# Gate and up products one group earlier, a split in three pieces, and five score banks at the end

### Which function is being tuned?

```python
x = L0_attn_hidden_states                      # (4, 1024, 128) float32
xn = layernorm(x)
# attention: 16 heads of 8, 4 key/value heads, rotary q and k, softmax over 1024 keys, output projection + bo
# SwiGLU, hidden size 384, integer weights times 1/127:
h = silu(xn @ wg.T) * (xn @ wu.T)
x = x + attention(xn) + h @ wd.T
```

### What does the change do?

Each gate and up product is made one group earlier than before: those of group 0 in the front part, ahead of the wait for `qa_loaded` and in the three banks of the first max units, with six copies on ACT there and three `hidden` calls on POOL; those of group g + 1 at steps 3, 4, 6, 7, 10 and 11 of group g. The down products go from steps 10 and 11 to steps 1 and 2, and the last group has no gate and up products. POOL's splitting of batches 1 to 3 (`split_later`), done in one piece in groups 0, 1 and 2, is cut into three pieces between other work of groups 0, 2 and 4, and the additions of `bo` go ahead of batch 0's split. From step 4 of the last group on, the scores go round in five banks and the jobs in two.

```diff
@@ -58,6 +58,8 @@
 Q_ROWS = P - HD * KV
 PROJECTED = (1, 0, 2, 3)
+
+LATER_IN = {0: 1, 2: 2, 4: 3}
 assert len(PROJECTED) == B
@@ -68,8 +70,10 @@
 MAX, GATE, UP, DOWN, NEG_T, CTX, STAGE, PROJ = "max", "gate", "up", "down", "neg_T", "ctx", "stage", "proj"
 CTX_END, STAGE_END = "ctx_end", "stage_end"
-JOB_AT = {1: (GATE, 0), 2: (UP, 0), 3: (GATE, 1), 4: (UP, 1), 5: (NEG_T, 1), 6: (GATE, 2), 7: (UP, 2), 8: (CTX, 0),
-          10: (DOWN, 0), 11: (DOWN, 1), 13: (NEG_T, 0), 16: (CTX, 1)}
+JOB_AT = {1: (DOWN, 0), 2: (DOWN, 1), 3: (GATE, 0), 4: (UP, 0), 5: (NEG_T, 1), 6: (GATE, 1), 7: (UP, 1), 8: (CTX, 0),
+          10: (GATE, 2), 11: (UP, 2), 13: (NEG_T, 0), 16: (CTX, 1)}
+
+FOR_NEXT = ((GATE, 0), (UP, 0), (GATE, 1), (UP, 1), (GATE, 2), (UP, 2), (NEG_T, 0))
 MIDDLE = (GATE, UP, DOWN, PROJ)
@@ -96,7 +100,7 @@
 def step_order(g, s):
     units = [(MAX, n) for n in range(PER * s + LEAD, PER * (s + 1) + LEAD) if g < NG - 1 or n < AU]
-    jobs = [JOB_AT[s]] if s in JOB_AT and (g < NG - 1 or JOB_AT[s] != (NEG_T, 0)) else []
+    jobs = [JOB_AT[s]] if s in JOB_AT and (g < NG - 1 or JOB_AT[s] not in FOR_NEXT) else []
     jobs += [OUT_AT[g][s]] if g in OUT_AT and s in OUT_AT[g] else []
     n = ahead(jobs)
     return units[:n] + jobs + units[n:]
@@ -123,14 +127,35 @@
     return h, (1, 0, 3, 2)[r % G], r // (2 * G), r // G % 2
-def score_bank(u):
-
+
+LAST = (AU - LEAD) // PER - 1
+TAIL_U = G * (LAST + 2)
+
+
+def ring_bank(slot):
+
+    tail = ring_slots(NG - 1) + sum(len(step_order(NG - 1, s)) for s in range(1, LAST + 1))
+    return S_BANKS + ((slot if slot < tail else tail + (slot - tail) % 2) + PER) % RING
+
+
+def slot_before(g, slot):
+
+    base = ring_slots(g)
+    return max(v for v in range(slot - RING, slot) if ring_bank(base + v) == ring_bank(base + slot))
+
+
+def score_bank(g, u):
+    if g == NG - 1 and u >= TAIL_U:
+        n = ring_slots(g) + sum(len(step_order(g, s)) for s in range(1, LAST + 1))
+        return (TAIL_U % S_BANKS, ring_bank(n - 2), ring_bank(n - 1), (TAIL_U + 1) % S_BANKS,
+                (TAIL_U + 2) % S_BANKS)[(u - TAIL_U) % (S_BANKS + 2)]
     return u % S_BANKS if u < SG - 1 else 1
-def score_before(u):
-
-    return max(v for v in range(-SG, u) if score_bank(v % SG) == score_bank(u))
+def score_before(g, u):
+
+    return max((v for v in range(-SG, u) if score_bank(g + v // SG, v % SG) == score_bank(g, u)
+                and u - v <= S_BANKS + 2), default=None)
 def attention_swiglu(nc, x, wf, wi, biases, bo, tables, identity, out):
...
@@ -401,6 +425,8 @@
                 if left > 2:
                     sp.wait_ge(a_ready, AU * (g + 1))
+                    if (g + 2) % KV == 0:
+                        sp.wait_ge(q_dma[(g + 2) // KV], BLOCK_DMAS)
                     load_parts(g + 2, qa[par], ka[par], qa_loaded[par])
                 if left > 1:
                     load_neg(g + 1, 0, 1 - par)
...
@@ -434,23 +459,33 @@
             pool.wait_ge(rstd_done, 3)
             normalise(pool, nc.gpsimd, 2, xn_done_pool)
-            def split_later(i):
-
-                slot, n = (i + 1) % 2, Q_STEPS * i
+            def rotate_later(i):
+
+                n = Q_STEPS * i
                 rows, twin = (raw[i][:, k, :] for k in range(2))
                 pool.wait_ge(raw_done, 2 * PROJECTED.index(i) + 2)
                 nc.gpsimd.tensor_tensor(rows, rows, rope[:, 0, :], ALU.mult).then_inc(q_step, 1)
                 nc.gpsimd.tensor_tensor(twin, twin, rope[:, 1, :], ALU.mult).then_inc(q_step, 1)
                 pool.wait_ge(q_step, n + 2)
+
+            def high_later(i):
+                slot, n = (i + 1) % 2, Q_STEPS * i
+                rows, twin = (raw[i][:, k, :] for k in range(2))
                 nc.gpsimd.tensor_tensor(rows, rows, twin, ALU.add).then_inc(q_step, 1)
                 if i in (1, 2):
                     pool.wait_ge(k_stored[i - 1], BLOCK_DMAS)
                     pool.wait_ge(q_stored_too[i - 1], BLOCK_DMAS)
                     pool.wait_ge(q_first, BLOCK_DMAS)
+                if i == 3:
+                    pool.wait_ge(q_dma[1], BLOCK_DMAS)
                 pool.wait_ge(q_step, n + 3)
                 nc.gpsimd.tensor_copy(part[:, slot, 0, :], rows).then_inc(q_step, 1)
                 pool.wait_ge(q_step, n + 4)
+
+            def low_later(i):
+                slot, n = (i + 1) % 2, Q_STEPS * i
+                rows, twin = (raw[i][:, k, :] for k in range(2))
                 nc.gpsimd.tensor_tensor(twin, rows, part[:, slot, 0, :], ALU.subtract).then_inc(q_step, 1)
                 pool.wait_ge(q_step, n + 5)
                 nc.gpsimd.tensor_copy(part[:, slot, 1, :], twin).then_inc(q_step, 1)
@@ -485,27 +520,6 @@
             def copy_v(g, par):
                 nc.gpsimd.tensor_copy(v_grp[par][:, :, 0:HD], v_all[:, :, g, :]).then_inc(v_grp_done, 1)
-            pool.wait_ge(ones_done, 2)
-            pool.wait_ge(v_done, 1)
-            copy_v(0, 0)
-            copy_v(1, 1)
-            pool.wait_ge(neg_step, NEG)
-            split_later(0)
-            pool.wait_ge(xn_done, 2)
-            pool.wait_ge(xn_done_act, 1)
-            for b in range(B):
-                nc.gpsimd.tensor_tensor(y_all[:, b * NT:(b + 1) * NT, :], y_all[:, b * NT:(b + 1) * NT, :],
-                                        bo_sb[:, :].unsqueeze(1).to_broadcast([P, NT, D]),
-                                        ALU.add).then_inc(bo_added, 1)
-
-            def later(b):
-                split_later(b)
-                for i, (_, n) in enumerate(BLOCKS):
-                    pool.dma_start(q_rows[b * KV:(b + 1) * KV, :, i, :, :].rearrange("g j d t -> (g j) d t"),
-                                   part[:, (b + 1) % 2, n, :]).then_inc(q_dma, 16)
-                pool.wait_ge(q_dma, BLOCK_DMAS * b)
-                pool.sem_inc(q_stored, 2)
-
             def hidden(g, c):
                 n = FC * g + c
@@ -519,14 +533,44 @@
                 pool.wait_ge(gated_done, 2 * n + 2)
                 nc.gpsimd.tensor_tensor(hid[:, c, :], th[:, c, :], gated[:, c, :], ALU.add).then_inc(hid_done, 1)
+            for c in range(FC):
+                hidden(0, c)
+            pool.wait_ge(xn_done, 2)
+            pool.wait_ge(xn_done_act, 1)
+            for b in range(B):
+                nc.gpsimd.tensor_tensor(y_all[:, b * NT:(b + 1) * NT, :], y_all[:, b * NT:(b + 1) * NT, :],
+                                        bo_sb[:, :].unsqueeze(1).to_broadcast([P, NT, D]),
+                                        ALU.add).then_inc(bo_added, 1)
+            pool.wait_ge(ones_done, 2)
+            pool.wait_ge(v_done, 1)
+            copy_v(0, 0)
+            copy_v(1, 1)
+            pool.wait_ge(neg_step, NEG)
+            rotate_later(0)
+            high_later(0)
+            low_later(0)
+            def store_later(b):
+                for i, (_, n) in enumerate(BLOCKS):
+                    pool.dma_start(q_rows[b * KV:(b + 1) * KV, :, i, :, :].rearrange("g j d t -> (g j) d t"),
+                                   part[:, (b + 1) % 2, n, :]).then_inc(q_dma[b], 16)
+
             def group(g, par):
                 split_max(g, 1)
-                for c in range(FC):
-                    hidden(g, c)
+                batch = LATER_IN.get(g)
+                if g + 1 < NG:
+                    hidden(g + 1, 0)
+                if batch:
+                    rotate_later(batch)
+                if g + 1 < NG:
+                    hidden(g + 1, 1)
+                if batch:
+                    high_later(batch)
                 if g + 1 < NG:
                     split_max(g + 1, 0)
-                if g + 1 < B:
-                    later(g + 1)
+                    hidden(g + 1, 2)
+                if batch:
+                    low_later(batch)
+                    store_later(batch)
                 if g + 2 < NG:
                     pool.wait_ge(pv_done, STEPS * (g + 1) + SLOTS)
                     copy_v(g + 2, par)
...
@@ -603,6 +647,10 @@
             root(slice(2 * NT, NTT), 2 * NTT + 3)
             nc.scalar.preload_act_table(ACT.Exp)
             copy_later(1, 1)
+            for c in range(FC):
+                act.wait_ge(ffn_up, 2 * (c + 1))
+                nc.scalar.activation(th[:, c, :], first_bank(c)[:, 0:CH], ACT.Tanh, scale=0.5).then_inc(gu_done, 1)
+                nc.scalar.activation(gu[:, c, :], first_bank(c), ACT.Copy).then_inc(gu_done, 2)
             act.wait_ge(rstd_done, 3)
             for t in range(NT):
                 n = (B - 1) * NT + t
@@ -637,13 +685,13 @@
                         exps(*after, range(n_ahead))
                     for kind, n in todo:
                         if kind == GATE:
-                            act.wait_ge(hid_done, FC * g + n + 1)
-                            act.wait_ge(ffn_up, 2 * (FC * g + n) + 1)
+                            act.wait_ge(hid_done, FC * (g + 1) + n + 1)
+                            act.wait_ge(ffn_up, 2 * (FC * (g + 1) + n) + 1)
```

(50 more changed lines are left out.)

### What did one profiled run look like?

How to read it: one execution, slowest core, us unless ns; L and a number is a source line. 1 busy time by engine, 2 the same in 40 slices (tenths; PEclk the granted TensorE clock), 3 DMA queues, 4 the chain that set the end, 5 groups by cost and what they waited for, 6 DMA issues and landing times.

```text
span 766.0 us, 13616 instructions
## 1 busy us (share of the span) xinstructions
PE 720.9 (94%) x4856; PEld 211.8 (28%) x4856; DVE 688.1 (90%) x1286; ACT 621.9 (81%) x1277; POOL 222.9 (29%) x364
## 2 busy tenths in 40 slices
PE   3598999999999999999999999999999999999997
PEld 1222222222222222323222222323222222323232
DVE  7688999999999999999999999999999999999911
ACT  1535989888888988888888978888897979888895
POOL 3408656473830302112030302112030302103030
PEclk9789999999999999999999999999999999999999
DMA  6511124031321101011111101011111101110020
GB/s 222 138 38 32 57 60 129 19 114 34 85 62 33 33 1 49 16 32 33 33 32 32 33 1 44 21 33 33 34 32 32 33 2 34 31 32 2 2 84 27
DMA packets 29450, 34.35 MB, mean 45 GB/s; under 512 B 5672, under 2 KB 20264, under 8 KB 29256
## 3 DMA queue, kind: packets, MB, share of 16 engines
q1 hardware_dynamic: 26600, 26.23, 12.5%
q0 software_dynamic: 1920, 5.12, 2.2%
q10 hardware_dynamic: 864, 2.15, 0.8%
HBM read 23.12 MB, written 9.96 MB: 43 GB/s over the span
## 4 chain that ended last, share of the span: by engine, by line
PE 74%; DVE 16%; ACT 5%; issue 2%; DMA 2%; SPq 1%; ACTq 0%; DVEq 0%
PE acc_ps L1002 29%; PE banks L916 19%; DVE mx L762 13%; PE banks L933 10%; PE banks L1007 8%; ACT probs L590 4%; PE banks L1021 3%; PE banks L1013 2%; PE banks L886 1%; PE banks L892 1%; PE banks L1056 1%; DMA k_rows<-part 1%; DMA y_all<-in_x 1%; DVE y_all L809 1%; PE banks L1029 1%
## 5 line engine op out<-in xcount | busy, mean ns | idle before, releaser
L762 DVE TENSOR_REDUCE mx<-banks 128x1 f32<-128x512 f32 x1024 | 639.2, 684 | 34.6 <-PE banks L916 32.0
L590 ACT ACTIVATE probs<-banks 128x512 f32<-128x512 f32 x1024 | 550.6, 605 | 95.0 <-PE banks L933 89.8
L933 PE MATMUL banks<-qc,kc 51*128 51x512 bf16 x1024 | 307.2, 383 | 10.8 <-ACT probs L590 7.1
L916 PE MATMUL banks<-ka,qa 48*128 48x512 bf16 x1024 | 302.7, 385 | 11.7 <-DVE mx L762 6.3
L1002 PE MATMUL acc_ps<-probs,v_grp 128*32 128x512 f32 x2048 | 273.4, 606 | 0.0
L916 PEld LDWEIGHTS banks<-ka,qa 48*128 48x128 bf16 x1024 | 67.8, 94 | 300.2 <-DVE mx L762 234.8
L471 POOL TENSOR_TENSOR neg_max<-row_max,nought 128x16 bf16<-128x16 f32 x31 | 6.8, 220 | 294.5 <-DVE row_max L768 294.5
L933 PEld LDWEIGHTS banks<-qc,kc 51*128 51x128 bf16 x1024 | 66.2, 94 | 46.6 <-ACT probs L590 43.3
L1007 PE MATMUL banks<-xn_T,w_ffn 128*128 128x256 f32 x192 | 67.1, 431 | 0.0
L1002 PEld LDWEIGHTS acc_ps<-probs,v_grp 128*32 128x32 f32 x2048 | 40.4, 108 | 82.1 <-ACT probs L590 54.5
L515 POOL TENSOR_TENSOR gated<-gu 128x256 f32<-128x256 f32 x48 | 35.1, 732 | 51.9 <-ACT gu L647 51.9
(11 more groups left out here) (94 smaller groups left out, 314.3 us busy)
## 6 DMA issues: line engine op xcount, KB each, us to landing
qa<-q_rows SPq DMA_DIRECT2D x32, 192.0 KB, 3.4
qc<-q_rows SPq DMA_DIRECT2D x64, 96.0 KB, 2.6
q_rows<-part POOLq DMA_DIRECT2D x18, 256.0 KB, 4.3
ka<-k_rows SPq DMA_DIRECT2D x32, 96.0 KB, 2.2
kc<-k_rows SPq DMA_DIRECT2D x32, 96.0 KB, 2.2
y_all<-in_x SPq DMA_DIRECT2D x4, 512.0 KB, 9.7
out<-y_all SPq DMA_DIRECT2D x16, 128.0 KB, 2.0
k_rows<-part SPq DMA_DIRECT2D x6, 192.0 KB
```

The lines of the kernel that those rows point to most:

```text
L590: nc.scalar.activation(probs[:, s % SLOTS, j, :], banks[:, score_bank(G * s + j), :], ACT.Exp, scale=SCALE).then_inc(exp_done, 1)
L762: nc.vector.tensor_reduce(out=mx[:, h, col, k:k + 1], in_=ps, op=ALU.max, axis=AX.X).then_inc(max_done, 1)
L916: nc.tensor.matmul(ps, qa[par][rows, j // 2, t * P:(t + 1) * P], ka[par][rows, k * W:(k + 1) * W], start=True, stop=True).then_inc(a_ready, 1)
L933: nc.tensor.matmul(banks[:, score_bank(u), :], kc[par][rows, kt * P:(kt + 1) * P], qc[par][rows, h, j // 2, :], start=True, stop=True).the ...
```

### How long did it take before?

| what | value |
| --- | --- |
| time, median of 3 (lowest to highest) | 770.75 us (769.08 to 771.15) |
| profiled execution | 768.65 us, span 766.0 us, mean granted clock 0.989 |
| PE busy | 720.9 us, 94% |
| DVE busy | 688.1 us, 90% |
| ACT busy | 621.9 us, 81% |
| POOL busy | 222.9 us, 29% |
| chain that ended last | PE 74%, DVE 16%, ACT 5% |

### Did it help?

About level: a run takes 0.48% less time than it did.

The changed kernel took 765.77 us (median of 22 runs, 762.96 to 768.73) where the kernel before took 769.67 us in runs beside it (767.26 to 771.15): a ratio of 0.9952, with a 95% interval of 0.9941 to 0.9964. The profiled span fell from 766.0 to 762.6 us.

The account below looks back on a forecast made before the run. PE and DVE were taken to limit each other through most of the run, with ACT the limit late in the last group. 770.75 - 2.6 (tail) + 0.3 (front) gave about 768.4 us, range 764.5 to 772.5 us.

Parts of the forecast that it names:

- the 2.6 us forecast for the end: Last group's tail: 1.6 us from four ACT copies gone plus 1 us from five banks, 2.6 us less in all.
- ACT is the limit from step 4 on, so four copies less are 1.6 us less.: Last group from step 4: ACT, 9.18 of 10 us busy, loses four copies of about 0.4 us, 1.6 us in all.
- Five banks let PE run ahead; 1 us.: Last group from step 4: exponentials waited 2.8 us for scores; PE running ahead over the jobs recovers 1 us.
- Steps 1 to 3 exchange gate and up for down products: nothing.: Last group, steps 1 to 3: gate and up products give way to down products, counted as no change in time.
- The same jobs in another order bring nothing in groups 0 to 14.: Groups 0 to 14: the same jobs on the same engines only trade places, so nothing was counted.
- GpSimd's pieces stayed off the path: POOL has idle time to spare, so its pieces should stay off the path; no time was counted.
- The front loses 0.3 us, perhaps recovered by a TensorE that has been kept busy.: Front: six ACT copies, about 3 us, precede the fourth batch's normalising, mostly in free time; 0.3 us lost, perhaps recovered.
- The feared way to a slower time: Front: products at half clock take 7 to 8 us, max units start 4 us late; 773.2 us; chance of slower 0.17.

### Why was the prediction right, and which of its steps were not?

The direction and the range were right: 768.4 us with 764.5 to 772.5 us was predicted, 765.77 us was measured, 3.9 us (0.5%) under the kernel before, where the forecast had 2.35 us. The kernel before took 769.67 us beside it, 1.1 us less than the 770.75 us from which the forecast was added up. That the 2.6 us forecast for the end came so close to the 2.80 us found there is luck, as the two terms of that sum show below.

**The main cause** lies in the last group, where no max units are left: it took 39.78 us before and 36.98 us after, 2.80 of the 3.4 us by which the profiled span fell. It is the five score banks together with the work taken out of the steps in which they are used, from step 4 on, and neither alone. With three banks, each late step was a closed round: the fourth score waits for the first exponential, the product with the values (1.0 us) follows on PE, and ACT waits 0.29 to 0.39 us for the next score; 2.45 us a step without a job, and no more than 2.51 us with a down or output product in it. With the three banks put back and the rest of the change left, the last group took 39.81 us, nothing gained (768.28 us in time). With only the five banks given to the kernel before, it took 38.50 us, because gate, up and down products still filled PE and ACT (769.27 us). Both together let 21 exponentials run without a gap, at 0.497 us each. From step 4 on alone, taking the work out brought 0.43 us, the five banks alone 1.28 us, and both 3.27 us (28.74 us before, 28.31, 27.46 and 25.47 us); steps 1 to 3 gave 0.47 us of that back. The five banks also leave the jobs two banks for four; no run has the one without the other.

The Trainium skill, page "Perfetto Trace Analysis", section "Optimization Strategy", says that the same gap coming back on an engine that should be saturated can mean too little buffer space in SBUF or PSUM; the traces agree, with 0.39 us in each of the last four steps when the three banks were put back, and none in those 21 exponentials with five.

Point by point:

- **"ACT is the limit from step 4 on, so four copies less are 1.6 us less."** This step failed. A busy share of 9.18 in 10 us was read as a limit (PE's was higher still, 9.38), but it was a round of waits between PE and ACT that shorter work hardly shortens: with the gate and up work gone from these steps, the down products too, and three banks kept, the gain from step 4 on was 0.43 us. With the five banks, the gate and up work's leaving was worth 0.86 us from step 4 on (27.46 us with the banks alone, 26.60 us when the down products were put back at steps 10 and 11), and 0.44 us in steps 1 to 3.
- **"Five banks let PE run ahead; 1 us."** Right as a mechanism; as a size 1.28 us alone, but 2.83 us once the jobs were gone. The sum of 2.6 us for the end came out near 2.80 us because the one term was counted too high and the other too low: the two effects do not add, each needs the other.
- **"Steps 1 to 3 exchange gate and up for down products: nothing."** They grew from 11.04 to 11.51 us. Without the down products they took 10.60 us, so the two cost 0.91 us there, to save 1.19 us in steps 8 to 15, a gain to which the prediction gave no term of its own: moving them was worth 0.22 us in the last group as a whole.
- **Not foreseen: a new wait.** When the scores run ahead, they reach the second half of the queries sooner than its negated maxima have come through GpSimd, PE, ACT and a transfer; PE stood 1.20 us and ACT 0.88 us. With ACT's copy of them before three exponentials instead of behind them, the last group took 35.98 us, 1.00 us less. So part of what the banks could give was lost here.
- **"The same jobs in another order bring nothing in groups 0 to 14."** Right: 647.94 us before, 647.99 us after, from the first product with the values to the begin of the last group. By this sum, GpSimd's pieces stayed off the path.
- **"The front loses 0.3 us, perhaps recovered by a TensorE that has been kept busy."** The loss did not show. The six products fitted into PE's wait (2.86 us; the wait fell from 5.31 to 0.64 us), and the first product with the values came 0.69 us earlier, which is less than the front differs between executions. The times of all runs say more. Take off what the last group saved, and 1.1, 1.2, 0.8 and 1.0 us of gain are left in the four kernels with the new front (the changed one, and those with three banks put back, with the down products late and with the maxima's copy first), against -1.1 us in the old front with five banks. None of these clears its interval by itself, but the granted clock of the whole execution was 0.988 to 0.989 on the mean in each of the four (53 executions), and 0.983 to 0.986 with the old front (53 executions). So about 1 us by a TensorE that runs longer at 2.4 GHz is likely; that the six products bring it is not shown, since the kernel before with six unused matmuls in the same place was run only once (768.53 us at 0.991). A loss of the size of 0.3 us may still lie under that gain.

The feared way to a slower time, the six products at half clock, did not come: from 28 to 34 us the granted clock was 1.00.

### What carries over to other kernels?

Where two engines hand buffers round and each shows short waits for the other in every step, a busy share of 90% need not be a limit: look at one step in the timeline, and see what it waits for when no job stands in it. More buffers and less work then have to be tried together, since either alone may show little: here 0.43 and 1.28 us, but 3.27 us together. And when a stage gets faster, look for the next input that it reaches too early; here it was a small transfer behind three exponentials.

### What was not expected of the hardware?

The front differed by up to 4.9 us between profiled executions, and the granted clock goes with it. "Lost" is the time at which the clock fell short of 1.00 in the two stretches, (1 - clock) times their length, summed:

| profiled kernel | front | clock, 34 to 44 us | clock, 44 to 70 us | lost, us | first product with the values, us |
| --- | --- | --- | --- | --- | --- |
| changed, maxima's copy first | new | 1.00 | 0.96 | 1.0 | 69.43 |
| changed | new | 0.66 | 1.00 | 3.4 | 71.09 |
| before, with six unused matmuls | old, with them | 0.83 | 0.93 | 3.5 | 71.94 |
| changed, down products late | new | 0.68 | 0.96 | 4.2 | 72.36 |
| before | old | 0.55 | 1.00 | 4.5 | 71.78 |
| before, with the five banks | old | 0.50 | 0.93 | 6.8 | 74.04 |
| changed, three banks put back | new | 0.57 | 0.90 | 6.9 | 74.34 |

The clock of 1.00 in the first row came after an idle time of 0.76 us for the queries that was much like the 0.64 us of the changed kernel, which got 0.66. That stretch of the variant with the copy first:

```profile
34.00:44.00 10.00, 9.35 (x60) 3.27 (x57) 9.78 (x16) 6.11 (x13) 9.53 (x11) 1.00 0.60 158
```

So the same program text in the front gave 69.4 to 74.3 us, by when TensorE ran at 1.2 and when at 2.4 GHz; single executions of this kernel can't be compared by their spans, only by stretches behind the front. The Trainium skill, page "TensorE: Matmul & The Clock Gate", section "What's actually happening", calls the slow phase at a kernel's start run-variable. These traces agree that it varies, though theirs comes later as well: from 70 to 74 us the granted clock was still 0.57 in the kernel before and in the changed one, and 0.84 with the copy first.

Exponentials that follow each other without a gap took 0.497 us each (21 in 10.43 us), though a record lasts 0.606 us on the mean of all 1024: one begins before the last has ended, and a sum of records would overstate ACT's work there by a fifth.
